# Ups 4 to 7 one by one between scores 10 to 13, and a first step without constant products

### What is the reference?

```python
x = x + attn(layernorm(x))        # 16 sequences of 256 tokens, 128 channels, 16 heads of 8, causal softmax
x = x + experts(layernorm(x))     # 6 experts, hidden 256, the best 2 of each token
# experts:
h = einsum('bsd,edh->ebsh', x, W1) + b1 ; h = gelu(h)
y = einsum('ebsh,ehd->ebsd', h, W2) + b2
out = einsum('ebsd,bse->bsd', y, combine)
```

### What does the change do?

Three edits. In a step's TensorE order ups 4 to 7 stand one ahead of each of scores 10 to 13, in place of two pairs behind scores 10 and 11 and behind scores 12 and 13. In the first step ten pairs of constant products go. And the transfers of the first pair's values are issued ahead of those of its row maxima.

```diff
             front(1)
+            values(0, 0)
             shift(0, 0, 0)
-            values(0, 0)
             stack(1, 1)
...
                     lower(f, 1)
+                if prev:
+                    up(f, 4)
                 score(p, buf, 10)
+                if prev:
+                    up(f, 5)
                 score(p, buf, 11)
-                if prev:
-                    up(f, 4)
-                    up(f, 5)
                 row_sums(p, 0)
 
+                if prev:
+                    up(f, 6)
                 score(p, buf, 12)
+                if prev:
+                    up(f, 7)
                 score(p, buf, 13)
-                if prev:
-                    up(f, 6)
-                    up(f, 7)
                 if more:
                     maxima(p + 1, 1 - buf, 0, 0, 1)
...
             maxima(0, 0, 1, 3, 4, banks=two_max)
-            warm(2)
             score(0, 0, 2)
             score(0, 0, 3)
             value(0, 0, 0)
             maxima(0, 0, 1, 4, 5, banks=two_max)
-            warm(2)
             score(0, 0, 4)
             score(0, 0, 5)
...
```

More of the change, by code:

```diff
@@ L1313, in step @@
                     lower(f, 1)
-                score(p, buf, 10)
-                score(p, buf, 11)
                 if prev:
                     up(f, 4)
+                score(p, buf, 10)
+                if prev:
                     up(f, 5)
+                score(p, buf, 11)
                 row_sums(p, 0)
-                score(p, buf, 12)
-                score(p, buf, 13)
                 if prev:
                     up(f, 6)
+                score(p, buf, 12)
+                if prev:
                     up(f, 7)
+                score(p, buf, 13)
                 if more:
```

### What did one profiled run look like?

How to read it: one execution, slowest core, us unless ns; L and a number is a source line. 1 busy time by engine, 2 the same in 40 slices (tenths; PEclk the granted TensorE clock), 3 DMA queues, 4 the chain that set the end, 5 groups by cost and what they waited for, 6 DMA issues and landing times.

```text
span 462.6 us, 18435 instructions
## 1 busy us (share of the span) xinstructions
PE 422.6 (91%) x7720; PEld 301.5 (65%) x7720; DVE 315.1 (68%) x902; ACT 240.0 (52%) x388; POOL 175.9 (38%) x179
## 2 busy tenths in 40 slices
PE   8687887997999999999999999999999799899997
PEld 3333444575776768676767777576867577576887
DVE  5666577556788568957788668857787358646754
ACT  2212432466456674658467665457467565467251
POOL 3623752441634362533443362524354162420100
PEclk9987989799999999999999999799999999899999
DMA  6995510165025611363026602363016501000000
GB/s 206 295 277 132 129 48 5 36 191 123 4 72 135 192 26 49 92 187 93 4 72 171 169 9 67 87 185 82 10 44 168 166 15 34 20 5 3 1 23 25
DMA packets 58024, 42.22 MB, mean 91 GB/s; under 512 B 19871, under 2 KB 56254, under 8 KB 56382
## 3 DMA queue, kind: packets, MB, share of 16 engines
q1 hardware_dynamic: 57054, 40.33, 32.2%
q10 hardware_dynamic: 896, 0.79, 0.5%
HBM read 23.41 MB, written 17.30 MB: 88 GB/s over the span
## 4 chain that ended last, share of the span: by engine, by line
PE 59%; DVE 14%; issue 7%; DMA 6%; ACT 6%; POOL 4%; SPq 3%; ACTq 1%; DVEq 0%; POOLq 0%
PE down L1258 15%; PE up L1243 11%; PE att L1176 6%; DVE neg_max L815 5%; DMA q_stack<-maxT 4%; PE score L1158 3%; POOL p_sum L537 3%; PE max L1117 3%; PE max L1124 2%; PE score L1152 2%; PE down L1267 2%; ACT probs L629 2%; PE att L1198 2%; PE up L1083 1%; SPq L359 1%
## 5 line engine op out<-in xcount | busy, mean ns | idle before, releaser
L629 ACT ACTIVATE probs<-score 128x512 f32<-128x512 f32 (+1 forms) x160 | 82.4, 552 | 86.2 <-PE score L1158 84.0
L537 POOL TENSOR_TENSOR p_sum<-p_sum,probs 128x256 f32<-128x256 f32 (+1 forms) x90 | 86.4, 960 | 70.9 <-ACT probs L629 62.5
L815 DVE TENSOR_REDUCE neg_max<-max 128x4 f32<-128x1024 f32 (+2 forms) x85 | 88.2, 1037 | 36.7 <-PE max L1124 36.4
L1258 PE MATMUL down<-w_sb,hidden 128*128 128x128 f32 x664 | 84.7, 281 | 0.0
L1258 PEld LDWEIGHTS down<-w_sb,hidden 128*128 128x128 f32 x664 | 77.4, 191 | 5.6 <-ACT hidden L647 3.8
L647 ACT ACTIVATE hidden<-up,b_col 128x512 f32<-128x512 f32 x87 | 57.9, 687 | 44.3 <-PE up L1243 44.0
L931 DVE SCALAR_TENSOR_TENSOR acc<-down,combine,acc 128x128 f32<-128x128 f32 x164 | 46.0, 344 | 39.8 <-PE down L1258 39.7
L1176 PE MATMUL att<-probs,v_diag 128*32 128x256 f32 (+7 forms) x1024 | 58.7, 317 | 6.7 <-ACT probs L629 2.6
L537 POOL TENSOR_TENSOR p_sum<-probs 128x896 f32<-128x896 f32 x15 | 31.7, 2111 | 59.0 <-ACT probs L629 59.0
L1176 PEld LDWEIGHTS att<-probs,v_diag 128*32 128x32 f32 x1024 | 37.3, 143 | 25.2 <-issue 14.8
L1158 PE MATMUL score<-q_stack,k_stack 51*32 51x160 bf16 (+7 forms) x2048 | 48.3, 226 | 0.0
(11 more groups left out here) (161 smaller groups left out, 645.0 us busy)
## 6 DMA issues: line engine op xcount, KB each, us to landing
q_stack<-q_scratch SPq DMA_DIRECT2D x7, 896.0 KB, 6.6
k_stack<-k_scratch SPq DMA_DIRECT2D x7, 896.0 KB, 6.9
q_scratch<-q_parts SPq DMA_DIRECT2D x16, 192.0 KB, 2.9
k_scratch<-k_parts SPq DMA_DIRECT2D x16, 192.0 KB, 3.2
xs<-L_attn_x SPq DMA_DIRECT2D x8, 256.0 KB, 3.2
k_scratch<-k_parts SPq DMA_DIRECT2D x16, 128.0 KB, 2.5
v_scratch<-v_tok SPq DMA_DIRECT2D x8, 256.0 KB, 3.6
v_diag<-v_scratch SPq DMA_DIRECT2D x32, 64.0 KB, 2.3
```

What stands on the lines that cost most here:

```text
L537: pool.tensor_tensor(total, sofar, new, ALU.add).then_inc(key_sums, 1)
L629: nc.scalar.activation(probs_of(u, 1)[:, 0, :], score_ps[n % 2][:, 0:UNIT_COLS[u]], ACT.Exp, scale=SCALE).then_inc(exps, 1)
L815: nc.vector.tensor_reduce(neg_max[:, b * NQ + qt, :].rearrange("p (f m) -> p f m", f=2)[:, :, hp:hp + n], ps[:, :, 0:n * keys].rearrange(" ...
L1258: last = mm(ps[:, t * C:t * C + C], hidden[:, (e * CH + c) % HIDS, t * P:t * P + P], w2_sb[:, e * CH + c, :], start=(c == 0), stop=(c == C ...
```

### How long did it take before?

| | us |
|---|---|
| median of 3 runs (lowest, highest) | 462.01 (460.21, 464.36) |
| the profiled execution, and its span | 464.41, 462.6 |
| TensorE matmuls busy | 422.6 (91%) |
| VectorE, ScalarE, GpSimd busy | 315.1, 240.0, 175.9 |
| products of constants (L1267, 94 matmuls) | 28.6 |

### What was expected?

The prediction took the steady step's stretch as bound by the way from scores 10 and 11 through ScalarE to up 6. It summed 462.0 + 7 - 3 = 466, rounded up for gelu 7 to 466.8 us, range 460.5 to 471.5.

### Faster or slower?

Run time went up by 5.8%.

| | before | after |
|---|---|---|
| median (lowest, highest), us | 463.19 (460.21, 465.02) | 492.0 (483.83, 499.67) |
| ratio, 95% interval | | 1.058 [1.050, 1.066] |
| profiled execution, its span, us | 464.41, 462.6 | 493.8, 491.9 |
| mean granted TensorE clock of that span | 0.967 | 0.903 |

The change makes the kernel 5.8% slower, and the time is far above the range that was given.

What follows compares the result with a forecast made beforehand.

Steps and rivals of the forecast that it cites:

- has spare time: From scores 10 and 11 through ScalarE to up 6: TensorE is not the bound, so only its idle time grows.
- the first step gains 3 us: First step: earlier values' transfers and dropped constant products save some 4 us, counted as 3 us because of the clock.
- The sum: Whole kernel: 462.0 + 7 - 3 = 466, rounded up for the extra delay of gelu 7 to 466.8 us.

### Why was the prediction wrong?

**The main cause.** With ups 4 to 7 one by one among the scores, TensorE stands idle for 1.91 us ahead of up 6 in six of seven steps (0.43 us or less before), and behind that idle time its granted clock falls from 1.00 to 0.50 (2.4 to 1.2 GHz) for some 3 to 7 us, in each of those six at up 6 or right behind it, and often once more at the start of the next step. With the whole change but the idle time filled by seven constant products the kernel took 469.3 us instead of 492.0, the clock held at 1.00 behind up 6, and a steady step took 52.6 us instead of 57.9. So the fall of the clock is 0.040 of the 0.058 (1.058 less 1.018), 18 us of 462; by medians 23 us. The loss doesn't need the changed first step: with the order of the ups alone changed the kernel took 493.6 us.

**Step by step.** The prediction had four.

1. That exponential 11, gelu 4 and up 6 move back by about 1.07 us in each step, 7 us in all, and that the later gelu 7 adds 0.8 us. The first part was about right: from up 0 to up 6 a steady step takes 13.3 us, where it took 12.1, or 12.8 where score 10 waited for its row maxima. The second was too small, for a reason that the prediction did not have: scores 12 and 13 ran in the wait for gelu 4 before, and now run behind up 6. From the start of up 6 to the first product for the row maxima behind up 7 it was 1.60 us, and it is 2.56 us with the idle time filled, 1.0 us more in each of six steps. With the clock held, the order costs 9.6 us (469.3 us with the idle time filled against 459.8 us with the change of the first step alone), where 7.8 us was taken for it.
2. That TensorE "has spare time" in this stretch, so that more idle time costs only its own length. This is the step that failed. The prediction priced the longer idle time as 1.07 us and never asked what the clock does behind it, although it named the clock for the first step. The idle time of 1.91 us cost 5.24 us more in a steady step (57.87 against 52.63 us with the idle time filled). Of these, 2.97 us came between up 6 and the last lower, because up 7, a value and a lower there ran at half clock: a lower of 16 products took 3.22 us instead of 1.98. The other 2.27 us came behind the last lower, with the second fall of the clock.
3. That the first step gains 3 us. By itself the change of the first step took 459.75 us against 462.06, ratio 0.998 [0.994, 1.003], which can't be told from nothing. The trace shows 4 us gained up to the first gate products; without the constant products the clock there lay at 0.50 from 46 to 66 us.
4. The sum. 9.6 us for the order with the clock held, 18 to 23 us for the clock, 2 us gained in the first step or nothing, is 26 to 33 us; 28.8 us was measured, where 4.8 was forecast. These terms are differences between the same few kernels, so they divide the measured loss and don't confirm it.

On the clock the page "TensorE: Matmul & The Clock Gate" of the Trainium skill (section "A second HAM failure mode: psum-queue depth-cycling") says that frequent short idle times between groups of matmuls can make the clock go back and forth between its two levels. The trace agrees in that the clock goes back and forth, with one idle time of 1.91 us in a step of 57.9 us and a clock of 0.50 behind it.

**Where the idle time comes from.** It is ScalarE's order that does it. Between exponential 11 and gelu 4 stands a table load of 1.28 us, which starts when exponential 11 has ended (213.67 and 213.69 us in a step of the changed kernel). The page "ScalarE activation tables: per-element evaluation and per-set limits" of the Trainium skill (section "What a function is on this engine") says that functions of two different sets are one load of 1283 ns apart; the trace has 1.28 us. Whatever delays exponential 11 therefore delays gelu 4 and up 6 as well, and up 6 ahead of scores 12 and 13 leaves TensorE nothing else to do in that time. Each half of the order alone is short of the loss: ups 4 and 5 ahead of scores 10 and 11 alone took 467.3 us with waits of 1.43 us, ups 6 and 7 ahead of scores 12 and 13 alone 466.5 us with waits of at most 0.89 us, where the kernel before took 460.3 us on the same chip.

**What stays open.** Not every idle time lowers the clock. In the trace of before TensorE waits 2.76 us for the row maxima in one step, and the clock stays at 1.00. With the order of the ups alone changed, the first of seven waits of 1.91 us was not followed by a fall, the other six were; of five waits of 1.43 us in the kernel with the first half of the order, one was; and in the filled kernel a wait of 1.55 us for row maxima was. That the long waits of the whole change lower it is shown by the kernel with the idle time filled; why others don't was not tried. Nor was the second low stretch, at the start of the next step, tried by itself: with the idle time filled it goes from three of four steps, but the kernel before and the one with the first step alone changed have one such stretch each without a long wait ahead of up 6.

### What carries over to other kernels?

Idle time on TensorE is priced by what the granted clock does behind it, not by its own length alone: when a reordering makes a wait in every step longer, look in the trace for stretches where the clock fell, and ask whether the new wait could add one to every step. When an engine's order is fixed, feed it first: a score that unblocks two exponentials and a table load belongs ahead of products that only their own gelu waits for, and independent products, such as scores 12 and 13 here, belong into the wait behind them. Constant products in the wait are a quick way to find out how much of a loss is the clock.

### What did the runs show of the hardware?

Seven constant products, 1.68 us of TensorE time in each of seven steps whose results nobody reads, made the kernel 23 us faster by medians (492.0 to 469.3 us). An idle time of 1.91 us was followed by a clock of 0.50, for longer than the idle time itself had lasted, in twelve of thirteen cases in the traces of two kernels (the whole change, and the order of the ups alone). The four runs of each of these two scatter by 16 and 20 us, where the kernel with the first step alone scatters by 3 us over ten runs and the kernel before by 11 us over thirteen.
